# Mixer of an eight-core kernel: SiLU on ScalarE in groups of four tiles, in place of tanh on ScalarE and a multiplication on VectorE

## The reference, cut to what the change touches

Four layers follow each other: a Mamba2 mixer, a ternary feed-forward, an attention with memories and a mixture of experts. The change touches the mixer alone.

## Time and profile before

| | |
|---|---|
| time, median of 3 runs | 772.87 us (770.99 to 773.34) |
| profiled execution, own time | 772.61 us |
| its span, slowest core | 770.8 us (cores 756.4 to 770.8) |
| PE busy | 623.1 us, 81% |
| DVE busy | 570.4 us, 74% |
| ACT busy | 358.8 us, 47% |
| POOL busy | 345.7 us, 45% |

### The profile page before, as it was taken

The page is one execution under the profiler, slowest core; times in us unless marked ns, Lnnn a source line. Parts: engine busy times, 40 slices in busy tenths (PEclk is TensorE's granted clock), DMA queues, the critical chain, the costliest instruction groups (busy, mean ns, idle before and its releaser), DMA issues. The chain is left out here.

```text
span 770.8 us, 14259 instructions; the slowest of 8 cores (756.4 to 770.8 us)
## 1 busy us (share of the span) xinstructions
PE 623.1 (81%) x5218; PEld 487.5 (63%) x5218; DVE 570.4 (74%) x1165; ACT 358.8 (47%) x645; POOL 345.7 (45%) x299
## 2 busy tenths in 40 slices
PE   5767979799898999988884289986996857489992
PEld 5546656577666776666653268876885744368882
DVE  2795999859998699977784498765997668445555
ACT  3765666546465666655442154432783302231220
POOL 4745676537655556757775030000653407112321
PEclk9998999989799999999998579997996779588998
DMA  8101000000000000004000500004331000000000
GB/s 242 73 20 32 14 13 7 11 12 13 5 13 12 14 14 12 13 6 143 14 13 9 180 1 1 1 1 144 95 123 31 2 1 0 6 0 2 1 1 28
DMA packets 32325, 25.48 MB, mean 33 GB/s; under 512 B 16264, under 2 KB 27972, under 8 KB 32256
## 3 DMA queue, kind: packets, MB, share of 16 engines
q1 hardware_dynamic: 30640, 22.97, 10.3%
q10 hardware_dynamic: 1616, 1.61, 0.7%
HBM read 23.24 MB, written 1.31 MB: 32 GB/s over the span
## 5 line engine op out<-in xcount | busy, mean ns | idle before, releaser
L729 POOL TENSOR_TENSOR mix_decay<-mix_decay,mix_cb 128x512 f32<-128x512 f32 x128 | 169.1, 1345 | 22.9 <-ACT mix_cb L588 15.4
L807 DVE SCALAR_TENSOR_TENSOR mix_xbc<-mix_ps_proj,keep_small,mix_xbc 128x512 f32<-128x512 f32 x144 | 107.9, 749 | 11.2 <-ACT mix_xbc L617 7.1
L581 ACT ACTIVATE mix_decay<-mix_ps_decay 128x1024 f32<-128x1024 f32 x64 | 65.6, 1025 | 44.2 <-PE mix_ps_decay L449 42.7
L74 PE MATMUL mix_ps_proj<-keep_x_hi,keep_w_hi 128*128 128x512 f32 x128 | 61.2, 478 | 14.0 <-DVE mix_xbc L807 11.1
L891 DVE TENSOR_TENSOR mix_state<-mix_state,mix_sums 64x256 f32<-64x256 f32 x64 | 43.3, 676 | 18.9 <-PE mix_ps_off L468 17.6
L76 PE MATMUL mix_ps_proj<-keep_x_hi,keep_w_lo 128*128 128x512 f32 x128 | 54.1, 423 | 0.0
L75 PE MATMUL mix_ps_proj<-keep_x_lo,keep_w_hi 128*128 128x512 f32 x128 | 54.0, 421 | 0.0
L2052 POOL TENSOR_TENSOR moe_h_lo<-moe_h,moe_h_hi 128x512 fp32r<-128x512 f32 x17 | 21.9, 1288 | 63.7 <-ACT moe_h_hi L2029 63.7
L559 ACT ACTIVATE mix_turned_y<-mix_ps_misc 128x256 f32<-128x256 f32 x64 | 24.6, 384 | 54.8 <-PE mix_ps_misc L323 54.5
L323 PE MATMUL mix_ps_misc<-mix_decay,mix_x_blocks 128*32 128x128 f32 x1024 | 42.4, 284 | 9.3 <-POOL mix_decay L729 7.8
L829 DVE SCALAR_TENSOR_TENSOR mix_xbc<-mix_th,mix_xbc 128x512 f32<-128x512 f32 x48 | 47.8, 995 | 2.8 <-ACT mix_th L597 2.8
(11 more groups left out here) (405 smaller groups left out, 1867.9 us busy)
## 6 DMA issues: line engine op xcount, KB each, us to landing
sum_gu_raw<-w_gate_up SPq DMA_DIRECT2D x8, 512.0 KB, 3.9
keep_mov<-parts_scratch SPq DMA_DIRECT2D x192, 4.0 KB
all_u<-x_groups SPq DMA_DIRECT2D x4, 512.0 KB, 10.1
mix_xbc<-w_proj SPq DMA_DIRECT2D x4, 512.0 KB, 11.1
mix_x_res<-x SPq DMA_DIRECT2D x16, 128.0 KB, 2.1
sum_d_raw<-w_down SPq DMA_DIRECT2D x8, 256.0 KB, 4.2
keep_stat<-parts_scratch SPq DMA_DIRECT2D x96, 8.0 KB
mix_xbc<-w1T SPq DMA_DIRECT2D x1, 768.0 KB, 6.7
```

The lines of the kernel that those rows point to most:

```text
L74: nc.tensor.matmul(out, l_hi, r_hi, start=first, stop=False)
L581: nc.scalar.activation(decay[:, m % 2], ps_decay[:], ACT.Exp).then_inc(exp_done, 1)
L729: mm = nc.gpsimd.tensor_tensor(d4[:, t], d4[:, t], cb[:, sc % 2, g:g + 1, :].broadcast_to([P, 8, Q]), ALU.mult)
L807: mm = nc.vector.scalar_tensor_tensor(to, ps_proj[:, tile % 2], conv_w[:, j, 3 - d:4 - d], to, ALU.mult, ALU.add)
```

```diff
@@ -128,7 +128,6 @@
         xbc = b.sb("xbc", [P, CONV, WIDTH])
         d_over_dt = b.sb("d_over_dt", [P, 2, H])
         gate = b.sb("gate", [P, 2, 4, GROUP])
-        th = b.sb("th", [P, 2, GROUP])
         decay = b.sb("decay", [P, 2, 2, 512])
         cb = b.sb("cb", [P, 2, G, Q])
         sums = b.sb("sums", [P, 2, 4, H])
...
@@ -207,7 +206,16 @@
         PIECES = WEIGHT // GROUP
         magnitudes_of = [idle_half[:, k * PIECES:(k + 1) * PIECES] for k in range(3)]
         SUMMED_AT = (UNITS - 9, UNITS - 8, UNITS - 1)
-        LEAD = 17
+        LEAD = 18
+
+        def silus_of(n):
+
+            if n < -5:
+                return {-9: (0, 4), -8: (4, 6), -7: (6, 8), -6: (8, 10)}.get(n, (0, 0))
+            if n == -5:
+                return 10, 12
+            tile = n + LEAD - 5
+            return (tile, tile + 4) if tile % 4 == 0 and tile < UNITS else (0, 0)
 
         def load_ternary(engine, k):
             rows = ins[("w1T", "w2T", "w3T")[k]].rearrange("(p x) c -> p (x c)", p=P)
@@ -367,13 +375,13 @@
                     if s == 2:
                         pe.wait_ge(cb_ready, 2 * c + 3)
                     scores(t0, s - 1)
-                if n in (-16, -14, -12):
-                    logs((n + 18) // 2)
-                if n == -13:
+                if n in (-17, -15, -13):
+                    logs((n + 19) // 2)
+                if n == -14:
                     pe.wait_ge(masks_in, 16)
                     sum_steps(0)
-                if n in (-7, -6, -5):
-                    sum_steps(n + 8)
+                if n in (-8, -7, -6):
+                    sum_steps(n + 9)
                 if 0 <= n + LEAD < UNITS:
                     tile = n + LEAD
                     g, j = tile // 16, tile % 16
@@ -546,7 +554,7 @@
             w_high(0)
             signs(0)
             log_one_plus(0)
-            act.wait_ge(halved, 1)
+            act.wait_ge(small_in, 16)
             act.wait_ge(init, 6)
 
             def body(i, m):
@@ -588,13 +596,6 @@
                         nc.scalar.activation(cb[:, sl].rearrange("z (k a) s -> z k a s", a=2)[:, :, odd],
                                              ps_misc[:, 0:4 * Q].rearrange("z (k s) -> z k s", k=4),
                                              ACT.Copy).then_inc(cb_ready, 1)
-                if 0 <= n + LEAD - 2 < UNITS and (n + LEAD - 2) % 16 < CONV:
-                    tile = n + LEAD - 2
-                    g, j = tile // 16, tile % 16
-                    act.wait_ge(conv_read, CONV * g + j + 1)
-                    wait(act, final, tile - 1)
-                    at = g % 2 * GROUP
-                    nc.scalar.activation(th[:, tile % 2], xbc[:, j, at:at + GROUP], ACT.Tanh).then_inc(th_ready, 1)
                 if 0 <= n + LEAD < UNITS:
                     tile = n + LEAD
                     g, j = tile // 16, tile % 16
@@ -618,46 +619,53 @@
                                              bias=conv_b[:, j:j + 1], scale=conv_w[:, j, 0:1]).then_inc(begun, 1)
                     else:
                         z = j - CONV
-                        wait(act, final, tile - 1)
                         wait(act, gated, 4 * (g - 1))
                         if g == 1 and z == 0:
                             act.wait_ge(parts_out, 16 * TILES)
-                        nc.scalar.activation(th[:, tile % 2], projected, ACT.Tanh, bias=z_b[:, z:z + 1], scale=0.5)
                         nc.scalar.activation(gate[:, g % 2, z], projected, ACT.Identity,
-                                             bias=z_b[:, z:z + 1], scale=0.5).then_inc(gate_read, 1)
+                                             bias=z_b[:, z:z + 1]).then_inc(gate_read, 1)
                 if inside(i, 4, q + 1, CHUNKS):
                     sl = (q + 1) % 2
                     if s == 1:
                         act.wait_ge(bt_done, c + 2)
                         wait(act, st_done, 2 * (c + 1))
                         nc.scalar.activation(b_tok[:], ps_turn[:], ACT.Copy).then_inc(btok_ready, 1)
+                if n in (-18, -16, -14):
+                    w_high((n + 20) // 2)
                 if n in (-17, -15, -13):
-                    w_high((n + 19) // 2)
-                if n in (-16, -14, -12):
-                    signs((n + 18) // 2)
+                    signs((n + 19) // 2)
+                if n == -13:
+                    high(0)
                 if n == -12:
-                    high(0)
+                    x_high(1)
                 if n == -11:
-                    x_high(1)
-                if n == -10:
                     for g in range(1, TILES):
                         log_one_plus(g)
-                if n in (-7, -6, -5):
-                    high(n + 8)
-                if n == -4:
+                if n in (-8, -7, -6):
+                    high(n + 9)
+                if n == -5:
                     w_out_high()
                 if n % 16 == 2 and 2 <= n // 16 + 2 < TILES:
                     g = n // 16 + 2
                     act.wait_ge(proj_done, 16 * (g - 1))
                     x_high(g)
 
+                for tile in range(*silus_of(n)):
+                    g, j = tile // 16, tile % 16
+                    if j < CONV:
+                        act.wait_ge(conv_read, CONV * g + j + 1)
+                        at = g % 2 * GROUP
+                        half = xbc[:, j, at:at + GROUP]
+                    else:
+                        act.wait_ge(gate_read, 4 * g + j - CONV + 1)
+                        half = gate[:, g % 2, j - CONV]
+                    nc.scalar.activation(half, half, ACT.Silu).then_inc(final, 1)
+
             run(act, body)
 
         @block.gpsimd
         def _(pool):
             nc.gpsimd.memset(x_blocks[:], 0.0).then_inc(init, 6)
-            pool.wait_ge(small_in, 16)
-            nc.gpsimd.tensor_scalar(small[:], small[:], 0.5, None, ALU.mult).then_inc(halved, 1)
 
             def one_plus(g):
                 pool.wait_ge(step_exp_done, g + 1)
@@ -697,26 +705,26 @@
                 q, s = m // 4, m % 4
                 n = 16 * i + m
                 c = 4 * i + q
+                if n in (-18, -16, -14):
+                    if n == -18:
+                        pool.wait_ge(w_lo_ready, 1)
+                    w_low((n + 20) // 2)
                 if n in (-17, -15, -13):
-                    if n == -17:
-                        pool.wait_ge(w_lo_ready, 1)
-                    w_low((n + 19) // 2)
-                if n in (-16, -14, -12):
-                    one_plus((n + 18) // 2)
+                    one_plus((n + 19) // 2)
+                if n == -13:
+                    split(0)
                 if n == -12:
-                    split(0)
-                if n == -11:
                     pool.wait_ge(x_lo_ready, 1)
                     x_low(1)
-                if n == -4:
+                if n == -5:
                     pool.wait_ge(wo_hi_ready, 1)
                     halves = lambda t: t.rearrange("p (j k) c -> p j k c", j=2)
                     nc.gpsimd.tensor_tensor(halves(wo_lo[:]), wo_raw, halves(wo_hi[:].bitcast(F32)), ALU.subtract).then_inc(wo_lo_ready, 1)
-                if n == -10:
+                if n == -11:
                     for g in range(1, TILES):
                         steps_of(g)
-                if n in (-6, -5, -4):
-                    split(n + 7)
+                if n in (-7, -6, -5):
+                    split(n + 8)
                 if n == -5:
                     pool.wait_ge(rows_in, 32)
                 if inside(i, 16, m + 1, UNITS):
@@ -789,7 +797,7 @@
                     if j == 0:
 
                         if g == 0:
-                            v.wait_ge(halved, 1)
+                            v.wait_ge(small_in, 16)
                             nc.vector.tensor_copy(xbc[:, :, 0:SPILL], conv_b[:, :, None].broadcast_to([P, CONV, SPILL])).then_inc(bias_set, 1)
                             v.wait_ge(bias_set, 1)
                     v.wait_ge(begun, conv + 1)
@@ -817,16 +825,6 @@
                         wait(v, st_done, 2 * (c + 1))
                         nc.vector.tensor_tensor(x_dec[:], turned, sums[:, sl, 1, :, None].broadcast_to([P, H, HP]),
                                                 ALU.mult).then_inc(xdec_ready, 1)
-                if 0 <= n + LEAD - 2 < UNITS:
-                    tile = n + LEAD - 2
-                    g, j = tile // 16, tile % 16
-                    if j < CONV:
-                        v.wait_ge(th_ready, CONV * g + j + 1)
-                        to = xbc[:, j, g % 2 * GROUP:g % 2 * GROUP + GROUP]
-                    else:
-                        v.wait_ge(gate_read, 4 * g + j - CONV + 1)
-                        to = gate[:, g % 2, j - CONV]
-                    nc.vector.scalar_tensor_tensor(to, th[:, tile % 2], 1.0, to, ALU.add, ALU.mult).then_inc(final, 1)
                 if inside(i, 4, q - 1, CHUNKS):
                     if s == 0:
                         slot, t0 = in_group(c - 1)
@@ -858,10 +856,10 @@
```

(14 more changed lines are left out.)

## The result

The changed kernel takes 762.11 us in the median of five runs, the kernel before 772.87 us. The ratio is 0.9859, with a 95% interval of 0.9825 to 0.9894: faster by 1.1 to 1.8%, some 11 us.

The account below looks back on a forecast made before the run. TensorE and VectorE were taken as both near full in the scan, with VectorE setting the pace ahead of it from 30 to 60 us. Sum: 772.9 - 8 - 12 + 11 = 764 us, range 748 to 786.

Parts of the forecast that it names:

- 8 us gained ahead of the scan: Prologue: without VectorE's multiplication each of 16 tiles takes 0.5 us less, 8 us gained in all.
- 12 us gained in the scan from VectorE's relief: Scan, 105 to 345 us: half of TensorE's 24 us of idle time goes with VectorE's load, 12 us gained.
- 11 us lost to the table loads and the group of SiLUs: Chunk ends in the scan: late copy and delayed exponentials, charged at 0.85 us net on 13 chunks, 11 us lost.
- the forecast's own 2.1 us for the two delays: Per chunk: ScalarE's copy of the turned product 1.3 us late, the next copy perhaps 0.8 us more behind the second load.
- The strongest rival named in the forecast: Scan: TensorE lacks slack, 2.1 us falls on each chunk (27 us), relief buys prologue and 5 us; 787 us; slower: chance 0.27.

## Why the forecast of the time held, and which of its steps did not

The forecast was 764 us and 762.1 us were measured. Its sum was: 8 us gained ahead of the scan, 12 us gained in the scan from VectorE's relief, 11 us lost to the table loads and the group of SiLUs. The gains were about right, the loss was too small, and a third gain was not in the sum at all. That the sum came within 2 us is in part luck: 4 to 10 us too little for the table loads and some 10 us of missing gain went against each other. The measured path from the kernel before to the changed one, each step as the difference of two ratios times 772 us, with an estimate of its uncertainty from the two 95% intervals:

| step | ratio behind it | us |
|---|---|---|
| kernel before | 1 | |
| projections 18 units ahead, not 17 | 1.0029 | +2 ± 2 (not clear of zero) |
| ScalarE and VectorE no longer wait for each other, gate's tanh reads SBUF and not PSUM; VectorE's multiplications stay, on idle data | 0.9903 | -10 ± 3 |
| four tanh in a row once per chunk | 0.9890 | -1 ± 5 (not clear of zero) |
| SiLU in place of tanh, so two table loads to each group | 1.0085 | +15 ± 5 |
| VectorE's multiplications taken out | 0.9859 | -17 ± 4 |

**The main cause of the gain: VectorE's 64 multiplications are gone.** With equal ones put back into the changed kernel, on data that nobody waits for, it took 778.8 us in place of 762.1. That is more than the whole gain of 11 us. The forecast gave this 20 us, 8 of them ahead of the scan and 12 in it. With the multiplications put back for the first 14 tiles only the kernel took 768.3 us, so some 7 us arise ahead of the scan and some 10 in it. Ahead of the scan that step was right in its mechanism and nearly so in its size: from 30 to 60 us VectorE's busy time fell from 28.8 to 19.3 us, and TensorE's waits for its taps, over the whole span, from 11.1 to 6.4 us. In the scan the size was near and the way there only in part the one forecast, as the clock was not in the sum. With the 64 multiplications put back TensorE's granted clock was lower, 0.887 in the mean of all cores and executions and 0.905 in the changed kernel, and on the four cores whose clock was 0.59 to 0.70 from 360 to 380 us the scan took some 6 us longer than on the other four. So some 6 of the 17 us came with the clock. In two kernels without table loads, with nearly the same clock (0.906 and 0.909), the same multiplications cost 23 us (762.2 and 740.6 us), so their price does not hang on that fall of the clock.

**VectorE and GpSimd held each other up.** The shortest multiplication took 0.68 us, the mean was 0.99 us, and one took 4.0 us, while GpSimd was reading and writing SBUF at the same time (kernel before, start, duration):

```profile
38.63 1.16 POOL L682 TENSOR_TENSOR mix_gate<-mix_xbc,mix_gate 64x512 bf16<-64x512 f32 x1
38.66 4.01 DVE L829 SCALAR_TENSOR_TENSOR mix_xbc<-mix_th,mix_xbc 128x512 f32<-128x512 f32 x1
...
39.75 2.36 POOL L691 TENSOR_TENSOR keep_x_lo<-all_u,keep_x_hi 128x1024 fp32r<-128x1024 f32 x1
```

It ended 0.6 us after GpSimd's second instruction did, about its own undisturbed length. The taps, whose one operand is in PSUM, kept their mean of 0.75 us in all kernels. GpSimd gained as well: its decay multiplication has a mean of 1281 ns after and 1345 before, over 128 of them, and 1337 ns again with VectorE's multiplications put back on idle data. What this was worth in time was not run apart. The Trainium skill, page "SBUF — State Buffer", section "Who interferes with whom", says that a VectorE instruction with two SBUF inputs contends with a GpSimd instruction that reads SBUF; the trace agrees, with the 4.0 us and the 1345 and 1337 ns above.

**The step that was too small: the table loads.** The forecast saw that ScalarE's copy of the turned product would come late, 1.3 us per chunk, that TensorE would wait for it, and that a further 0.8 us might be lost behind the second load. It then charged 0.85 us per chunk, 11 us, as if most of that would be absorbed. With tanh in the same places, and so without 27 of the 28 loads, the kernel took 740.6 us: the loads cost 21 us, 1.5 us for each of the 14 pairs, of 2.57 us that a pair lasts. With VectorE's extra work present they cost 15 us, 1.1 us a pair. In the changed kernel TensorE waits 20.6 us in all for that copy ahead of the sums' product (the product of the time steps with the summing masks), 13.6 us before and 8.6 us without the loads. So the charge of 11 us was 4 to 10 us too small, and the forecast's own 2.1 us for the two delays, 27 us in all, would have been 6 to 12 us too large. The two loads' shares were not run apart.

The Trainium skill, page "ScalarE: Activation LUTs", section "What ACT_TABLE_LOAD costs", gives about 1283 ns for the load and about 1380 ns more for a drain. The trace agrees with the first. It shows no drain: in the changed kernel ScalarE's read of a projected tile ends at 207.58 us, the load starts at 207.60, and the first SiLU at 208.89, so here a switch takes 1.3 us, and the measurement decides.

**The step that was missing: the hand-overs.** Before, ScalarE could not write a tile's tanh until VectorE had multiplied the tile two before it, which used the same one of the two tanh buffers. For a gate tile that multiplication stands in the same unit of VectorE's queue, behind other work, and the wait stood ahead of the read that frees the PSUM buffer, and ahead of all of ScalarE's later work. It sat idle 34.3 us there, over 16 tiles, and 9.7 us after the change. One of these waits in the kernel before (start, duration, idle time before):

```profile
331.35 0.68 DVE L829 SCALAR_TENSOR_TENSOR mix_xbc<-mix_th,mix_xbc 128x512 f32<-128x512 f32 x1
332.11 0.69 ACT L625 ACTIVATE mix_th<-mix_ps_proj,keep_small 128x512 f32<-128x512 f32 x1 [3.85 <-issue]
333.27 0.38 ACT L559 ACTIVATE mix_turned_y<-mix_ps_misc 128x256 f32<-128x256 f32 x1
333.70 1.10 PE L340 MATMUL mix_ps_misc<-keep_dt,keep_sum_masks 128*128 128x64 f32 x8 [2.52 <-ACT mix_turned_y L559]
```

The profile names no releaser for six of the 16 waits, 17.4 us, but each of the six ends 0.08 to 0.09 us behind the end of such a multiplication, as here. With the 8.2 us that the profile gives to VectorE itself, 25.6 of the 34.3 us are waits for VectorE; the other 8.7 us are for TensorE. The last two lines show how a wait reaches TensorE: the copy comes late behind it, and TensorE stands still 2.52 us for the copy.

With tanh in place on the old schedule, equal work on VectorE and no waits between the two, the kernel took 763.7 us; with the waits, and the same lead, 775.4. The forecast counted what the buffer's multiplication costs VectorE and not what its two counters cost ScalarE. Whether the waits or the gate's move from PSUM to SBUF count for more in the 10 us was not run apart.

**The strongest rival named in the forecast** was that the full 2.1 us of delay falls on every chunk, and VectorE's relief buys only 5 us in the scan, for 787 us. The kernel took 762.1 us. The loads cost 15 to 21 us and not 27, VectorE's relief in the scan was twice the 5 us, and the hand-overs were in neither sum.

**Whether the table loads and VectorE's work add up is open.** Taking the loads out is worth 15 us with VectorE's extra work and 21 us without it; taking the work out is worth 17 us with the loads and 23 us without them. The difference of 6 us is uncertain by 7, so it is not shown that one hides a part of the other.

## What to carry to other kernels

Where a step goes over two engines through a small buffer, price both: the busy time that it takes and the waits of its counters on the engine that runs in program order; the second was 10 us of 772 here, as much as the net gain. Where the profile names no releaser for a wait, look at what the program waits for there and compare the ends: here half of the waits in question were settled so. A delay that the timeline shows ahead of a copy that the fullest engine waits for should not be discounted without a row that shows the slack: 0.85 us a chunk was charged here, out of 2.1 us worked out, and 1.1 to 1.5 us a pair of loads was measured. A group of table functions between two loads pays by how few loads it needs: grouping itself changed nothing that could be measured. Work put back on idle data prices an engine's load without its hand-overs, but the granted clock has to be compared too before the price is put down to that engine.

## What the runs showed of the hardware that was not expected

A switch of ScalarE's function table lasted 1283 ns in all 28 cases of the mixer, with hardly any idle time ahead of it (0.3 us in sum for either 14), and a SiLU in place costs the same 0.62 us as tanh does in place of it (0.62 us, in the kernel without the loads). A VectorE multiplication of two SBUF tiles stretched from 0.68 to 4.0 us beside two GpSimd instructions in a row. Four cores of one execution had a granted clock of 0.59 to 0.70 from 360 to 380 us where the other four, with the same program, had 1.00; their scan was some 6 us longer.
